# Routing by expert region inside stage 3 of a four-stage Perceiver layer

**Profiler page.** One profiled execution on the slowest core, in us unless ns is written; L12 is line 12 of the kernel. 1 busy time (PEld: TensorE's weight loads), 2 busy tenths in 40 slices (PEclk: granted clock), 3 DMA queues, 4 the chain that ended last, 5 costly groups with the idle time before them and its releaser, 6 DMA issues. The chain is left out here.

```text
span 1949.2 us, 30192 instructions
## 1 busy us (share of the span) xinstructions
PE 1752.5 (90%) x9884; PEld 1328.4 (68%) x9885; DVE 999.7 (51%) x1988; ACT 792.0 (41%) x1442; POOL 543.6 (28%) x464
## 2 busy tenths in 40 slices
PE   6999997699999999579999999999833799999995
PEld 4777775577777777448888888888622566666663
DVE  5777774557777776754334334433359322223221
ACT  4776773445554455343233233232143132233221
POOL 6334331023433333400000000000024244444443
PEclk9999999799999999889999999999976899999998
DMA  5333321423333222574144234333151255554553
GB/s 192 106 113 113 117 109 61 136 71 114 113 88 94 89 89 77 169 203 116 49 125 125 58 108 125 103 82 106 43 226 72 60 91 93 96 96 90 94 94 63
DMA packets 109882, 203.19 MB, mean 104 GB/s; under 512 B 11152, under 2 KB 30352, under 8 KB 107408
## 3 DMA queue, kind: packets, MB, share of 16 engines
q1 hardware_dynamic: 93712, 164.90, 27.5%
q0 software_dynamic: 16128, 37.76, 10.6%
HBM read 122.40 MB, written 63.44 MB: 95 GB/s over the span
## 5 line engine op out<-in xcount | busy, mean ns | idle before, releaser
L1689 DVE TENSOR_TENSOR lv_oT<-lv_pv,lv_oT 128x512 fp32r<-128x512 f32 x128 | 88.2, 690 | 266.6 <-ACT lv_oT L1579 266.0
L1579 ACT CAST lv_oT<-lv_pv 128x512 fp32r<-128x512 f32 x128 | 75.1, 588 | 345.5 <-PE lv_pv L1831 345.5
L114 PE MATMUL lv_out<-lv_wvo,lv_oT 128*128 128x512 f32 x512 | 202.5, 396 | 0.0
L116 PE MATMUL lv_out<-lv_wvo,lv_oT 128*128 128x512 f32 x512 | 202.0, 395 | 0.0
L115 PE MATMUL lv_out<-lv_wvo,lv_oT 128*128 128x512 f32 x512 | 202.0, 394 | 0.0
L1541 POOL COPY front<-lv_x 128x512 f32<-128x512 f32 x32 | 18.5, 615 | 552.5 <-DMA out<-front 474.7
L2045 POOL DMA_INDIRECT out<-ex_y,ex_to_row x72 | 114.4, 1588 | 193.3 <-DMA out<-ex_y,ex_to_row 128.3
L2260 DVE TENSOR_TENSOR ex_gated<-ex_gu_ps,ex_gated 128x256 f32<-128x256 f32 x72 | 30.5, 424 | 222.1 <-ACT ex_gated L2117 222.1
L2334 PE MATMUL ex_y_ps<-ex_wd,ex_aT 128*128 x288 | 136.1, 595 | 1.4 <-issue 0.6
L114 PE MATMUL ex_gu_ps<-ex_wgu,ex_hT 128*128 x288 | 120.8, 419 | 11.1 <-issue 7.4
L116 PE MATMUL ex_gu_ps<-ex_wgu,ex_hT 128*128 x288 | 114.0, 396 | 0.0
(11 more groups left out here) (310 smaller groups left out, 4375.1 us busy)
## 6 DMA issues: line engine op xcount, KB each, us to landing
lv_probs<-probs SPq DMA_DIRECT2D x96, 256.0 KB, 4.0
ls_qr<-ls_turned SPq DMA_DIRECT2D x128, 128.0 KB, 2.4
probs<-ls_parts SPq DMA_DIRECT2D x64, 256.0 KB, 2.3
front<-in_xT SPq DMA_DIRECT2D x8, 1024.0 KB, 5.5
front<-in_x SPq DMA_DIRECT2D x8, 1024.0 KB, 6.4
xa_xres<-in_x SPq DMA_DIRECT2D x8, 1024.0 KB, 5.0
front<-x SPq DMA_DIRECT2D x8, 1024.0 KB, 6.0
lv_xres<-x SPq DMA_DIRECT2D x8, 1024.0 KB, 8.0
```

What stands on the lines that cost most here:

```text
L114: nc.tensor.matmul(out, a[0], b[0], start=first, stop=False)
L116: return nc.tensor.matmul(out, a[1], b[0], start=False, stop=last)
L1579: nc.scalar.copy(oT[0][:, t % 2, :, b * S:(b + 1) * S], pv_ps[b % 2][:, :].rearrange("p (h q) -> p h q", h=NH)).then_inc(s["o_hi"], 1)
L1689: nc.vector.tensor_tensor(oT[1][part], pv_ps[b % 2][:, :].rearrange("p (h q) -> p h q", h=NH), oT[0][part].bitcast(F32), ALU.subtract).the ...
```

**Timings so far.**

| What | before |
|---|---|
| median time of three runs | 1958.58 us (1957.97 to 1958.67) |
| profiled execution, span | 1949.2 us |
| TensorE (PE) busy in it | 1752.5 us, 90% |
| VectorE (DVE) busy | 999.7 us, 51% |
| ScalarE (ACT) busy | 792.0 us, 41% |
| GpSimd (POOL) busy | 543.6 us, 28% |

**Reference program.**

```python
h = _rmsnorm(x, rms_weight)               # x is layer-normalised before
ht = h.reshape(-1, d)                     # 4096 tokens x 512
probs = softmax(ht @ router_w)            # 8 experts
topv, topi = top_k(probs, 2)
topv = topv / sum(topv)
w_dense = zeros((t, e)).at[arange(t)[:, None], topi].set(topv)
g = einsum('td,edf->tef', ht, w_gate)
u = einsum('td,edf->tef', ht, w_up)
eo = einsum('tef,efd->ted', silu(g) * u, w_down)
moe = einsum('te,ted->td', w_dense, eo)
sh = silu(ht @ sw_gate) * (ht @ sw_up) @ sw_down
out = x + moe + sh
```

**Patch.** Routing moves into stage 3, one group of four tiles at a time. DRAM gets a region of T + 128 rows for each expert (`hx`), and each token's normalised row is scattered to the next free row of both its experts' regions, with four words behind it: token number, code of the first choice, share of the second choice and lead of the first. The shares come from a tanh. Stage 3 also reads the expert gate/up weights, 256 KB in a tile, splits them into high and low parts (ScalarE, VectorE), and writes both to DRAM (`wx`). In its tail it loads the first two experts' split weights, and fills the rows behind each region's end with pads. The expert stage then works out 71 tiles' experts and start rows from the eight region ends, loads 128 consecutive rows per tile by a plain DMA from ScalarE's queue, and loads the remaining experts' weights as it goes. The additions to `out` wait for the earlier ones only where the expert changes. Buffers of stage 3 now share the room of the later weight slab, and the latents' raw buffer becomes single.

```diff
-NTE = T * TOPK // P + E
+NTE = T * TOPK // P + E - 1
+REGION = T + P
+HX = H + 4
 latent_values, sync:
+            def expert_store(g, t):
+                sp.wait_ge(s["wx_lo"], g * TG + t + 1)
+                ...
+                for j, part in enumerate((wx_high, wx_low[t % 2])):
+                    sp.dma_start(dst[:, j, t, :], part[:, :].bitcast(F32)).then_inc(s["wx_out"], 16)
 latent_values, gpsimd:
+            def scatter(g):
+                pool.wait_ge(s["routed"], g + 2)
+                settle(pool, s["settled_pool"])
+                for t in range(TG):
+                    for k in range(TOPK):
+                        nc.gpsimd.indirect_dma_start(
+                            hx_dram, bass.IndirectOffsetOnAxis(ap=slot_i[:, k, t:t + 1], axis=0), h[:, t, :], None
+                        ).then_inc(s["scattered"], 16)
             copy(0)
             with pool.Fori(1, G) as g:
+                scatter(g - 1)
                 copy(g)
+            scatter(G - 1)
+            pool.wait_ge(s["scattered"], G * TG * TOPK * 16)
 latent_values, scalar:
             def normalise(g):
                 act.wait_ge(s["stats"], g + 1)
-                act.wait_ge(s["h_out"], g * 16 + 16)
+                if first(g):
+                    act.wait_ge(s["w_lo"], W_PARTS)
+                else:
+                    act.wait_ge(s["scattered"], g * TG * TOPK * 16)
+            def leads(g):
+                act.wait_ge(s["lead_in"], g + 1)
+                nc.scalar.activation(h[:, :, HX_LEAD], lead, ACT.Tanh, scale=0.5).then_inc(s["lead_out"], 1)
+            def expert_high(g, t):
+                ...
+                nc.scalar.activation(wx_high[:, :], wx_low[t % 2][:, :].bitcast(F32), ACT.Copy,
+                                     scale=rms_w[:, t:t + 1]).then_inc(s["wx_hi"], 1)
+            act.wait_ge(s["out_mm"], NT)
+            for e in range(SOON):
+                act.dma_start(slab[:, e].bitcast(F32), wx_dram[e]).then_inc(kept_sem[f"w_in{e}"], 16)
+            normalise(G - 1)
+            ...
+            act.wait_ge(s["ends"], 1)
+            for e in range(E):
+                end = act.value_load(ends_i[0:1, e:e + 1], min_val=e * REGION, max_val=e * REGION + T)
+                act.dma_start(hx_dram[bass.ds(end, P), :], d["empty"]).then_inc(kept_sem["pad_rows"], 16)
 latent_values, vector:
+            def pick(step, k, src, out):
+                step(nc.vector.tensor_reduce(top[:, k, :], src, AX.X, ALU.max))
+                step(nc.vector.tensor_tensor(same[:, :, :], src, spread(top[:, k, :]), ALU.is_equal))
+                step(nc.vector.tensor_tensor(same[:, :, :], same[:, :, :], orders, ALU.mult))
+                step(nc.vector.tensor_reduce(out, same[:, :, :], AX.X, ALU.max))
+                step(nc.vector.tensor_tensor(hot[:, k], orders, spread(out), ALU.is_equal))
+            def slots(g):
+                step = route_chain(g, 11)
+                dve.wait_ge(s["rank_mm"], g + 1)
+                ...
+                step(nc.vector.tensor_copy(filled[:, 0, :], filled[:, TG, :]))
+                for t in range(TG):
+                    step(nc.vector.tensor_tensor(filled[:, t + 1, :], filled[:, t, :], total[:, t, :], ALU.add))
+                ...
+                nc.vector.tensor_copy(slot_i[:, :, :], top).then_inc(s["routed"], 1)
+            def expert_low(g, t):
+                ...
+                nc.vector.scalar_tensor_tensor(low[:, :], low[:, :].bitcast(F32), rms_w[:, t:t + 1], wx_high[:, :].bitcast(F32),
+                                               ALU.mult, ALU.subtract).then_inc(s["wx_lo"], 1)
                 elif (t, q) == (2, 2):
                     router(g)
                     gated_low(g, 1)
+                    first_choice(g)
+                elif (t, q) == (2, 3):
+                    second_choice(g)
 ...
                 elif (t, q) == (3, 2):
                     base(g, 2)
+                    slots(g)
 latent_values, tensor:
+            def ranks(g):
+                pe.wait_ge(s["chosen"], g + 1)
+                ...
+                nc.tensor.matmul(small_bank(g)[:, 0:TG * E], before, taken, start=True, stop=True)
+                nc.tensor.matmul(small_bank(g)[:, TG * E:2 * TG * E], ones[:, :], taken, start=True, stop=True).then_inc(s["rank_mm"], 1)
 experts, sync:
+            for e in range(SOON):
+                down_weights(e)
+            expert_loads(SOON)
             for e in range(E):
+                sp.wait_ge(s[f"w_in{e}"], 32)
+                sp.nop().then_inc(s["w_ready"], 1)
+                if e + SOON + 1 < E:
+                    expert_loads(e + SOON + 1)
 experts, gpsimd:
-                pool.wait_ge(s["wgu_hi"], e + 1)
-                nc.gpsimd.tensor_tensor(low, low.bitcast(F32), high.bitcast(F32), ALU.subtract).then_inc(s["wgu_lo"], 1)
 ...
-                    hs[:, i, :], None, h_dram, bass.IndirectOffsetOnAxis(ap=from_row[r][:, i:i + 1], axis=0)
-                ).then_inc(s[f"gather{i}"], 16)
 experts, scalar:
-                for c in range(HC):
-                    weight = low.bitcast(F32)[:, c, :]
-                    last = nc.scalar.activation(weight, weight, ACT.Copy, scale=rms_w[:, c:c + 1])
 ...
+            def load(k, i):
+                n = k * UE + i
+                if not first(k):
+                    act.wait_ge(s["hT_mm"], n - UE + 1)
+                    act.wait_ge(s["shared"], n - UE + 1)
+                row = act.value_load(at(row_of, n), min_val=0, max_val=E * REGION)
+                act.dma_start(hs[:, i, :], hx_dram[bass.ds(row, P), :]).then_inc(s[f"loaded{i}"], 16)
 experts, vector (from the eight region ends to the tables of 71 tiles; the one-hot tiles are gone):
-            for n in range(TOPK * NT // PB):
 ...
-                nc.vector.tensor_tensor(row_hot[:, n % 2], number.unsqueeze(1).broadcast_to([P, PB, P]),
-                                        part_f[0][:, k, t:t + PB].unsqueeze(2).broadcast_to([P, PB, P]), ALU.is_equal)
 ...
+            step(nc.vector.tensor_tensor(per[:, :], filled[:, TG, :], region, ALU.subtract))
 ...
+            nc.vector.scalar_tensor_tensor(adds_before[:, :], alike[:, :], -16.0, adds_full,
+                                           ALU.mult, ALU.add).then_inc(s["tables"], 1)
```

More of the change, by code:

```diff
@@ L1378, in latent_values @@
     nkv_v = nkv_dram.rearrange("(n b k) d -> n k b d", b=BT, k=S)
     probs_v = [a.rearrange("n (b k) q -> n k b q", b=BT) for a in probs_dram]
-    ident = sb("lv_ident", [P, P], F32)
+    square, table = tables
+    ident, before = square[:, 0:P], square[:, P:2 * P]
+    ones = sb("lv_ones", [P, P], F32)
+    token_of, order, region = (table[:, a - C_TOKEN:z - C_TOKEN] for a, z in ((C_TOKEN, C_FIRST), (C_FIRST, C_SLOT), (C_SLOT, C_ADDS)))
+    room = slab.rearrange("p e j c f -> p (e j c f)")
@@ L1382, in latent_values, with shared_room @@
+    def shared_room(start, *shape):
+        names = "abc"[:len(shape)]
+        return room[:, start:start + int(np.prod(shape))].rearrange(
+            f"p ({' '.join(names)}) -> p {' '.join(names)}", **dict(zip(names, shape)))
     kvscale = sb("lv_kvscale", [P, 1], F32)
     rms_w = sb("lv_rms_w", [P, HC], F32)
-    wvo = [sb(f"lv_wvo{i}", [P, NH, H], F32R) for i in range(2)]
-    wgu = [sb(f"lv_wgu{i}", [P, HC, 2 * F], F32R) for i in range(2)]
-    wd = [sb(f"lv_wd{i}", [P, FC, H], F32R) for i in range(2)]
@@ L1387, in latent_values @@
-    wr = [sb(f"lv_wr{i}", [P, HC * E + P - E], F32R) for i in range(2)]
+    WVO = 0
+    OT = WVO + 2 * NH * H
+    HT = OT + 4 * NH * P
+    WGU = HT + 2 * HC * GW
+    wvo = [shared_room(WVO + i * NH * H, NH, H) for i in range(2)]
+    wgu = [shared_room(WGU + i * HC * 2 * F, HC, 2 * F) for i in range(2)]
+    wr_wd = sb("lv_wr_wd", [P, 2 * HC * E + 2 * FC * H], F32R)
+    wr = [wr_wd[:, i * HC * E:(i + 1) * HC * E + P - E] for i in range(2)]
+    wd = [wr_wd[:, 2 * HC * E + i * FC * H:2 * HC * E + (i + 1) * FC * H].rearrange("p (c f) -> p c f", c=FC) for i in range(2)]
@@ L1394, in latent_values, with small_bank, at_last @@
     h, xb = front
-    hT = [sb(f"lv_hT{i}", [P, HC, GW], F32R) for i in range(2)]
+    h_rows = h[:, :, 0:H]
+    hT = [shared_room(HT + i * HC * GW, HC, GW) for i in range(2)]
     act_f = sb("lv_act", [P, FC, GW], F32)
     aT = [sb(f"lv_aT{i}", [P, FC, GW], F32R) for i in range(2)]
-    lgT = h[0:E, 0, :]
+    lgT = x2[0:E, TG - 1, :]
+    def small_bank(g):
+        return out_ps[0] if isinstance(g, int) and g == G - 1 else ring[0]
+    def at_last(g):
+        return isinstance(g, int) and g == G - 1
@@ new lines, in latent_values @@
+    wx_high = sb("lv_wx_high", [P, 2 * F], F32R)
+    wx_low = [sb(f"lv_wx_low{i}", [P, 2 * F], F32R) for i in range(2)]
+    ends_i = sb("lv_ends_i", [P, E], I32)
+    placed = sb("lv_placed", [P, TOPK, TG, E], F32)
+    lg, masked = placed[:, 0], placed[:, 1]
+    same = sb("lv_same", [P, TG, E], F32)
+    hot = sb("lv_hot", [P, TOPK, TG, E], F32)
+    chosen = sb("lv_chosen", [P, TG, E], F32)
```

(131 more changed lines are left out.)

503 lines of the change are left out of this document (239 added, 264 removed).

**Outcome.** The edit saved 3.2% of the run time.

| What | before | after |
|---|---|---|
| median time of four runs | 1958.28 us | 1895.97 us |
| lowest and highest | 1956.59 to 1958.67 us | 1891.79 to 1899.61 us |
| profiled execution, span | 1949.2 us | 1890.0 us |

The ratio of the times is 0.968, with a 95% interval of 0.966 to 0.970: the kernel is 62 us faster. The profiled execution of the kernel before took 1951.7 us, 6.9 us under its median, and that of the kernel after 1891.8 us, 4.2 us under. So the spans differ by 59 us, and a term of a few us that is read from one pair of traces is uncertain by as much.

The account below looks back on a forecast made before the run. Stage 3 and the expert tiles were taken as bound by TensorE, the prologue between them by neither. 1958.6 - 77 (prologue) - 5.5 (one tile) + 11 (tail) + 7 (loop) = 1894 us; predicted 1895 us, range 1878 to 1920.

Parts of the forecast that it names:

- the prologue: Between stage 3 and the first expert transpose: of 90 us, routing, one-hot placing, splitting and indirect gather go, saving 77 us.
- some tiny steps: In the prologue: about a dozen tiny vector steps stay, 5 us at 0.4 each.
- plain load: In the prologue: a plain load of rows stays, about 4 us, with some crowding by weight loads.
- bound by TensorE, they keep their pace: Expert tiles: TensorE, busy 330 of 340 us, sets about 5.5 us a tile, so the pace stays though additions are freer.
- One tile fewer: Expert stage: one tile fewer saves 5.5 us.
- The tail of stage 3: Last group's routing before its scatter, and last normalisation waiting for the scatter before, cost 11 us.
- The loop of stage 3: Added VectorE and ScalarE work in stage 3's groups costs 1 us a group, 7 us in all.
- their new steps delay the halves that TensorE waits for: Loop of stage 3: VectorE and ScalarE have room, but their new steps delay TensorE's inputs, 1 us a group, 7 in all.

**Why the prediction was right, and where its steps were not.**

The forecast was 1895 us and the kernel took 1896.0 us. That the total came within 1 us is luck: the gain of the expert stage's tiles was 23 us larger than forecast, and it made up for most of the 28 us by which three other terms came out worse than forecast.

**The main cause, the prologue: right.** The forecast said that of the 90 us between stage 3 and the first expert tile 77 would go, since routing, one-hot placing, splitting and gathering leave it and some tiny steps and a plain load stay. Measured, the prologue went from 90.2 to 16.8 us, a saving of 73.4. The steps took 6.3 us, close to the 5 forecast, though for another reason: there were 25 of them at 0.25 us, not a dozen at 0.4. The load of rows took 9.7 us instead of 4, while the weights were being loaded too. That GpSimd's work was behind the 4.4 us steps is shown by the kernel before with nothing but GpSimd's half of the weight split left out: the steps fell to 0.17 us, the prologue to 56.1 us and the time from 1959.5 to 1929.6 us (one run). So between a third and a half of the whole gain came already with GpSimd out of the way of VectorE's routing (22 us against the traced execution of the kernel before, 30 us against its median). That run leaves the work out and does not do it elsewhere, so this is the most that moving it could give; the rest came with the move of the routing.

**The expert tiles: the step "bound by TensorE, they keep their pace" failed.** It was read from a busy share of 330 of 340 us. The tiles came every 5.54 us, and in the kernel after they come every 5.30 us, most of them 5.14 or 5.15 us apart. With the additions made serial again in the kernel after, the pace went to 5.89 us and the time to 1945.6 us; with the gathers replaced by plain loads in the kernel before, it stayed at 5.52 us. So the chain of additions set the pace, each landing in 4.7 us and the next starting 0.84 us later. The page showed this chain only near the end, because followed back from there it crosses to TensorE at 1745 us, and a busy share of 97% hid the rest. It can be seen in TensorE's timeline. In a tile of the kernel before, the next gate/up product starts 0.51 us after the last transposes:

```profile
1808.66 0.38 PE L2345 MATMUL ex_aT_ps<-ex_const,ex_gated 128*128 128x128 f32 x2
1809.17 0.49 PE L114 MATMUL ex_gu_ps<-ex_wgu,ex_hT 128*128 x1
```

In one of the kernel after, 0.14 us:

```profile
1805.75 0.38 PE L2445 MATMUL ex_aT_ps<-square,ex_gated 128*128 128x128 f32 x2
1805.89 0.48 PE L128 MATMUL ex_gu_ps<-slab,ex_hT 128*128 x1
```

ScalarE stood between: in its order, the scaling of an older tile's result, which waits for an old addition, comes before the copy of the next tile's rows. In ScalarE's waits of the kernel before, 1600 to 1920 us:

```profile
ACT ex_y L2124 <- DMA out<-ex_y,ex_to_row: 56.1, 23, 3.5
```

The pace is worth 0.24 us times 70 steps, 17 us. One tile fewer is worth 5.5 us, as forecast. The stretch behind the last tile's transposes is 6.4 us shorter, 23.7 us, and with serial additions in the kernel after it was 31.7 us, so this gain comes from the additions too. From the first tile on the stage gained 28.6 us where 5.5 were forecast.

**The tail of stage 3: the mechanism was right, the size was not.** The forecast gave 11 us for the last scatter and the normalisation that waits for the one before; the tail grew by 28.9 us. It missed that 4 MB of weight loads are issued just when the scatter that the normalisation waits for is in flight. Issuing them behind the normalisation cut the tail from 67.5 to 54.2 us, and the kernel from 1896.0 to 1889.4 us. That leaves a growth of 15.6 us, against the 11 forecast.

**The loop of stage 3: the step "their new steps delay the halves that TensorE waits for" was the smaller part.** 7 us were forecast, 13.8 were measured (the loop took up to 4 us more in other profiles of the same code). TensorE's waits for halves from VectorE are 2.6 us of it. Its waits for normalised rows, held back until the scatter of the group before had landed, are 5.8 us, and 4.9 us are more busy time. The forecast counted neither. Leaving the weight split out of all groups but the first took 9.1 of the 13.8 us away, and the wait for normalised rows with them, so most of the growth came with the split and its traffic and not with the routing. How much of it is the split's steps and how much its traffic stays open.

The forecast was therefore off by +7 us on the loop, +18 us on the tail, +4 us on the prologue and -23 us on the expert tiles.

**What to carry to other kernels.**

A routing or table chain of tiny vector steps is worth moving under a stage that another engine bounds, but look first at whether its steps are slow because GpSimd works beside them: here that alone was 34 of the 90 us of the prologue. Before calling a loop bound by TensorE, divide the stretch by its iterations and compare with the fastest iteration in the same trace; here ten tiles in a row at 5.13 to 5.17 us stood in the trace of the kernel before, against a mean of 5.54. A prefetch is better issued behind the last DMA that the critical path waits for than in front of it: here that gave 6.6 us.

**What the runs showed of the hardware.**

- VectorE's eight-element steps took 4.4 us beside GpSimd's subtractions and 0.17 us without them. I had read the durations, but not thought that a third of the prologue hung on GpSimd.
- Serial additions cost more in the kernel after than in the one before: 5.89 against 5.54 us a tile, with landings of 5.0 and 4.7 us. The reason for the slower landing stays open.
- A scatter of 4 tiles (eight indirect DMAs) had landed 13.6 us after its first issue, and 24.7 us after it with 4 MB of weight loads issued meanwhile from another engine.
- Two other DMAs beside weight loads took two and a half to three times their median: 9.67 us for a row load whose median is 3.1 us, and 12.06 us for an addition whose median is 4.8 us. That the loads caused it was not tested for these two. The late addition held up one tile: its step took 9.4 us where most take 5.14.
